# Score buffers of four heads by 256 queries, and the gated layer between the halves of an attention step

## The chip, the cores and the metric

The kernel runs on one core of a Trainium2 chip. The metric is the device time of one execution in microseconds (us); lower is better. Before the change the median of three runs is 2744.95 us (2743.07 to 2747.64).

## The reference, cut to what matters

The input is x, 4 batches of 2048 tokens with 256 features. After a layer norm, two branches are computed from the same normalised x and added to x: causal attention with 16 heads of 16 features, and a gated layer whose inputs and weights are rounded in blocks of 16 to a four-bit float grid.

```
xn  = layernorm(x)
q, k, v = split(xn @ Wqkv.T); 16 heads of 16
att = softmax(mask(q k^T / 4)) v;  attention = att @ Wout.T + bout
gate, y = fp4(xn) @ fp4(w_gate).T, fp4(xn) @ fp4(w_up).T        # 704 wide
layer = fp4(silu(gate) * y) @ fp4(w_down).T
out = x + attention + layer
```

## The kernel before, in words

Four phases run one after the other: weights, projection to q, k and v, row maxima of the scores (so that the softmax needs no maximum later), and `main_phase`, which holds attention and the gated layer. The change lies in `main_phase` alone. Its loop runs over 4 batches; inside, the order of every engine's instructions is written out by hand, and the engines meet by semaphores.

Attention in `main_phase`: a *step* takes one group of 4 heads (`hg`), one chunk of 512 queries (`c`) and one block of 128 keys (`j`). There are 160 steps in a batch. Because of the causal mask a chunk c has 4(c+1) key blocks; its last four lie on the diagonal, where the first 0, 128, 256 or 384 queries see no key of the block (`skip`), and the next 128 are masked by four small matmuls that add -1e30 (L917). So 112 steps of a batch are 512 queries wide, and 16 each are 384, 256 and 128 wide.

In each step TensorE (PE) makes the scores (`scores`, L913) in two halves. Half 0 is heads 0 and 1 with all queries, in the PSUM buffer S0 (128 keys x 2 heads x 512 queries, two banks), half 1 is heads 2 and 3 in S1. A score matmul covers 32 keys, so four of them make a block of 128 keys. ScalarE (ACT) takes the exponential of each half (`exps`, L1060) into `probs`, two buffers per half. Then `values` (L931) multiplies the previous step's exponentials of all four heads with v and adds them up in O, which has one accumulator for even and one for odd chunks. `scores` of a half waits until the previous step's exponential of that half is done (its S buffer is free then); `values` waits for both.

Beside it the gated layer handles one tile of 128 tokens per 10 steps; k is the place of a step in its ten. Its pieces on PE: at k = 0 `down` of the tile before last (18 matmuls, L991) and `x_turn` (two transposes, L944); `gate` at k = 2 and 5, `up` at 3 and 6 (6 matmuls each, L951); `h_turn` at 8 (four transposes) and 9 (two, L981). The first tile of a batch has its pieces two steps later. At k = 1, 4 and 7 there is no piece; such steps are called free below. All these pieces use other PSUM buffers, F0 and F1.

The order around the change: PE issues in a step `scores` half 0, `scores` half 1, `values` of the previous step, then the gated piece. ACT issues both exponentials, then what belongs to the piece: after `x_turn` the copy `xt_hi` (L1085), after `gate` three activations (L1067 to L1070), after `h_turn` the copy `ht_hi` (L1075). VectorE (DVE) follows with `x_low` (L1223), `gate_chunk` (L1229 to L1239), `h_low` (L1254), the rounding steps and, one step after a chunk has ended, `normalise` (L1266 to L1283), which frees O. SyncE loads the next chunk's q (`q_st`) when O is free. GpSimd (POOL) does the blockwise scalings. Every engine works its instructions in this order.

Of the kernel before, what the change touches and what calls it, by code (L numbers as in the profile page):

```python
# [14 lines left out]
P = 128  # L15
# [19 lines left out]
NHG = H // HG  # L35
SLOT = 32
QC = 512
NQC = T // QC
NKB = T // P
PARTS = 3  # L40
# [719 lines left out]
class Step:  # L760


    def __init__(self, n, hg, c, j):
        self.n, self.hg, self.c, self.j = n, hg, c, j
        self.diagonal = j >= c * (QC // P)
        self.skip = max(0, j * P - c * QC)
        self.width = QC - self.skip
        self.first, self.last = j == 0, (j + 1) * P == (c + 1) * QC
        self.chunk = hg * NQC + c


def attention_steps():
    steps = []
    for hg in range(NHG):
        for c in range(NQC):
            for j in range((c + 1) * (QC // P)):
                steps.append(Step(len(steps), hg, c, j))
    return steps


# [14 lines left out]
def main_phase(nc, once, loop_sems, wts, ident, x_rows, bout, out_rows, dram):  # L795
# [1 line left out]
    steps = attention_steps()  # L797
    nsteps = len(steps)
    chunks = NHG * NQC
    last_step = [st.n for st in steps if st.last]  # L800
    tiles = T // P
    per_tile = nsteps // tiles
    assert per_tile == 10
# [5 lines left out]
    with ExitStack() as ctx:  # L809
# [9 lines left out]
        def sems(name):  # L819
            return [sem(f"{name}{p}") for p in range(2)]  # L820
# [2 lines left out]
        q_st, k_st = two("q_st", [P, HG, QC], BF16), two("k_st", [P, HG, T], BF16)  # L823
        ident_bf, future = sb("ident_bf", [P, P], BF16), sb("future", [P, P], BF16)
        v_in, v_sb = sb("v_in", [P, NKB, D]), two("v_sb", [P, NKB, HG * SLOT])
        probs = [two(f"probs{h}_", [P, 2, QC]) for h in range(2)]
        o_turned = sb("o_turned", [P, QC])
        o_rsum = sb("o_rsum", [P, QC // SLOT])
        o_packed = sb("o_packed", [P, T])
        o_heads = sb("o_heads", [P, NHG // 2, T])  # L830
        S = [ps(f"S{h}", [P, 2, QC]) for h in range(2)]
        O = [ps(f"O{c}", [P, QC]) for c in range(2)]

        F = [ps(f"F{f}", [P, 512]) for f in range(2)]
# [14 lines left out]
        group_ld, q_ld, v_ld, v_ready = sems("group_ld"), sems("q_ld"), sem("v_ld"), sem("v_ready")  # L849
        v_slots, k_ones = once("v_slots"), [once(f"k_ones{p}") for p in range(2)]  # L850
        scored, exped = sems("scored"), sems("exped")
        pv_done, o_free, o_norm = sem("pv_done"), sems("o_free"), sem("o_norm")
        norm_ld, xn_made, y_ld, y_init = sem("norm_ld"), sem("xn_made"), sems("y_ld"), sem("y_init")
        x_rs, x_normed, x_rounded, x_ready = sem("x_rs"), sem("x_normed"), sem("x_rounded"), sem("x_ready")
        xt_ps, xt_hi_done, xt_lo_done = sem("xt_ps"), sem("xt_hi_done"), sem("xt_lo_done")
# [9 lines left out]

        def spare(m):

            return S[m % SPARE // 2][:, m % 2, 0:D]

        prime(nc, primed)  # L870
        block = ctx.enter_context(nc.Block())
# [32 lines left out]
        def _(pe):  # L904
            def scores(b, st, half):

                p = st.hg % 2
                pe.wait_ge(exped[half], b * nsteps + st.n + PRIMED)
                if st.n == 0:
                    pe.wait_ge(y_final, b * tiles + PRIMED)  # L910
                for s in (2 * half, 2 * half + 1):
                    for at in quarters():
                        ins = pe.matmul(S[half][at, s % 2, 0:st.width], k_st[p][:, s, st.j * P + at.start:st.j * P + at.stop],  # L913
                                        q_st[st.c % 2][:, s, st.skip:QC], start=True, stop=not st.diagonal)
                    if st.diagonal:
                        for at in quarters():
                            ins = pe.matmul(S[half][at, s % 2, 0:at.stop], ident_bf[:, at], future[:, 0:at.stop],  # L917
                                            start=False, stop=True)
                ins.then_inc(scored[half], 1)

            def values(b, st):

                for half in range(2):
                    pe.wait_ge(exped[half], b * nsteps + st.n + 1 + PRIMED)
                o = O[st.chunk % 2]
                if st.c == 0 and st.first:
                    pe.wait_ge(v_ready, b * NHG + st.hg + 1 + PRIMED)
                if st.first:
                    pe.wait_ge(o_free[st.chunk % 2], b * (chunks // 2) + st.chunk // 2 + PRIMED)
                for s in range(HG):  # L930
                    ins = pe.matmul(o[s * SLOT:(s + 1) * SLOT, st.skip:QC], v_sb[st.hg % 2][:, st.j, s * SLOT:(s + 1) * SLOT],  # L931
                                    probs[s // 2][st.n % 2][:, s % 2, 0:st.width], start=st.first, stop=st.last)
                ins.then_inc(pv_done, 1)

            def x_turn(b, n):
                pe.wait_ge(x_ready, b * tiles + n + 1 + PRIMED)
# [58 lines left out]
            def project(b, m):  # L995
                pe.wait_ge(o_norm, b * (chunks // 2) + (NHG // 2 - 1) * NQC + m // (QC // P) + 1 + PRIMED)
                if m < SPARE:
                    pe.wait_ge(exped[m % SPARE // 2], b * nsteps + nsteps + PRIMED)
                else:
                    pe.wait_ge(y_final, b * tiles + m - SPARE + 1 + PRIMED)  # L1000
                for pair in range(NHG // 2):
                    ins = pe.matmul(spare(m), o_heads[:, pair, m * P:(m + 1) * P], wts["out"][:, pair, :],  # L1002
                                    start=pair == 0, stop=pair == NHG // 2 - 1)
                ins.then_inc(proj_ps, 1)

            pe.wait_ge(consts, 4)
            with pe.Fori(0, B) as b:
                for st in steps:
                    n, k = divmod(st.n, per_tile)
                    op, ch = gated_op(n, k)  # L1010
                    if st.c == 0 and st.first:
                        if st.hg < 2:
                            pe.wait_ge(k_ones[st.hg], 1)
                        pe.wait_ge(group_ld[st.hg % 2], b * (2 * 16 * group_dmas) + 16 * group_dmas * (st.hg // 2 + 1) + PRIMED)
                    if st.first:
                        pe.wait_ge(q_ld[st.c % 2], b * (chunks // 2 * 16 * q_dmas) + 16 * q_dmas * (st.chunk // 2 + 1) + PRIMED)
                    scores(b, st, 0)
                    scores(b, st, 1)
                    if st.n:
                        values(b, steps[st.n - 1])  # L1020
                    if k == 0 and n >= 2:
                        down(b, n - 2)
                    if op == "turn":
                        x_turn(b, n)
                    elif op == "gate":
                        gate(b, n, ch)
                    elif op == "up":
                        up(b, n, ch)
                    elif k in (8, 9) and n >= 1:
                        h_turn(b, n - 1, k - 8)  # L1030
                down(b, tiles - 2)
                values(b, steps[-1])
                for m in range(tiles):
                    if m == FLUSH_TURN:
                        for part in range(2):
                            h_turn(b, tiles - 1, part, flush=True)
                    elif m == FLUSH_DOWN:
                        down(b, tiles - 1)
                    project(b, m)

        @block.scalar
        def _(act):
# [9 lines left out]
                              y[:, first:last, :]).then_inc(y_st if first else y_head_st, 16)  # L1052

            def exps(b, st, half):
                act.wait_ge(scored[half], b * nsteps + st.n + 1 + PRIMED)  # L1055
                if st.n >= 2:
                    act.wait_ge(pv_done, b * nsteps + st.n - 1 + PRIMED)
                else:
                    act.wait_ge(pv_done, b * nsteps + PRIMED)
                act.activation(probs[half][st.n % 2][:, :, 0:st.width], S[half][:, :, 0:st.width], ACT.Exp,  # L1060
                               scale=SCALE).then_inc(exped[half], 1)

            def gate_parts(b, n, ch):
# [13 lines left out]
            with act.Fori(0, B) as b:  # L1077
                for st in steps:
                    n, k = divmod(st.n, per_tile)
                    op, ch = gated_op(n, k)  # L1080
                    exps(b, st, 0)
                    exps(b, st, 1)
                    if op == "turn":
                        act.wait_ge(xt_ps, b * tiles + n + 1 + PRIMED)
                        act.activation(xt_hi[:, :], F[0][:, 0:KD * P], ACT.Copy).then_inc(xt_hi_done, 1)  # L1085
                    elif op == "gate":
                        gate_parts(b, n, ch)
                    elif k in (8, 9) and n >= 1:
                        h_high(b, n - 1, k - 8)
                    if k == 9 and n + HEAD_TILES < tiles:  # L1090
                        if n == 0:
                            act.wait_ge(y_st, b * (16 * (len(STORES) - 1)) + PRIMED)
                        load_tile(b, n + HEAD_TILES)
# [8 lines left out]
        def _(pool):  # L1102
# [26 lines left out]
            def place_v(b, hg):  # L1129

                pool.wait_ge(v_ld, b * 16 + 16 + PRIMED)
                if hg >= 2:
                    pool.wait_ge(pv_done, b * nsteps + last_step[(hg - 1) * NQC - 1] + 1 + PRIMED)
                else:
                    pool.wait_ge(pv_done, b * nsteps + PRIMED)
                pool.sem_inc(aside, 1)
                pool.tensor_copy(v_sb[hg % 2][:, :, :].rearrange("p n (h s) -> p n h s", s=SLOT)[:, :, :, 0:DH],  # L1137
                                 v_in[:, :, hg * HG * DH:(hg + 1) * HG * DH].rearrange("p n (h d) -> p n h d", d=DH)) \
# [39 lines left out]
        def _(dve):  # L1178
# [6 lines left out]
            with dve.Fori(0, B) as b:  # L1185
# [76 lines left out]
                def normalise(chunk):  # L1262

                    hg, c = divmod(chunk, NQC)
                    dve.wait_ge(pv_done, b * nsteps + last_step[chunk] + 1 + PRIMED)
                    dve.transpose(o_turned[:, :], O[chunk % 2][:, :]).then_inc(o_free[chunk % 2], 1)  # L1266
                    dve.wait_ge(o_free[chunk % 2], b * (chunks // 2) + chunk // 2 + 1 + PRIMED)
                    turned = o_turned[:, :].rearrange("p (a s) -> p a s", s=SLOT)
# [132 lines left out]
```

## Time and profile before

| | us |
|---|---|
| span of the profiled execution | 2742.3 |
| its time beside the median of the runs | span 2742.3, runs 2743.07 to 2747.64 (median 2744.95) |
| TensorE busy | 2513.9 (92%) |
| ScalarE busy | 2031.9 (74%) |
| VectorE busy | 1935.2 (71%) |
| GpSimd busy | 723.5 (26%) |
| main loop, one batch | about 435 |

The profiled execution has a span of 2742.3 us from its first to its last instruction; the time of a run also holds what lies around the span, and the median of the runs is 2.65 us above it. Busy times say how long each engine had an instruction at work; matmuls overlap and their ends are modelled, so a PE row of 0.61 us for 8 matmuls can be followed by the next instruction 0.44 us after its start. The `main_phase` loop begins at about 1000 us.

### The profile page before, as it was taken

How to read it: one execution, taken by the hardware profiler on the slowest of the kernel's cores; microseconds unless marked ns; L12 is line 12 of the kernel's file. 1: busy time of each engine (PE TensorE's matmuls, PEld its weight loads, DVE VectorE, ACT ScalarE, POOL GpSimd, SP SyncE). 2: the span in 40 equal slices, each digit the busy share in tenths (PEclk: the TensorE clock that was granted, in tenths of full speed). 3: DMA queues.
4: the chain of work that ended last, by engine and by line, in shares of the span. 5: the costliest groups of instructions: out<-in, count | busy, mean ns of one | idle time of the engine just before them, and what ended most of it. 6: DMA issues, size and time to landing. Idle time of an engine off the chain costs nothing.

```text
span 2742.3 us, 79793 instructions
## 1 busy us (share of the span) xinstructions
PE 2513.9 (92%) x28980; PEld 1370.3 (50%) x28980; DVE 1935.2 (71%) x5533; ACT 2031.9 (74%) x3502; POOL 723.5 (26%) x550
## 2 busy tenths in 40 slices
PE   2995999999999949999999999999999999999999
PEld 1883444444444424554554555545545555454455
DVE  6895999999999936656655656655656555566655
ACT  1564999999999937777758777775777775877775
POOL 3564333334433222212112111211212111212211
PEclk9998999999999979999999999999999999999999
DMA  2685455555555332202222023033122131220200
GB/s 67 237 269 134 70 72 75 75 76 75 74 71 70 48 81 41 49 26 40 48 80 47 26 36 52 22 67 76 23 48 41 26 77 49 42 48 24 42 25 32
DMA packets 118706, 177.08 MB, mean 65 GB/s; under 512 B 25648, under 2 KB 95024, under 8 KB 117808
## 3 DMA queue, kind: packets, MB, share of 16 engines
q1 hardware_dynamic: 97392, 147.33, 28.5%
q10 hardware_dynamic: 16576, 15.73, 2.2%
q0 software_dynamic: 4352, 8.92, 1.1%
q8 instruction: 237, 3.88, 0.7%
q14 instruction: 149, 1.22, 0.2%
HBM read 129.37 MB, written 42.53 MB: 63 GB/s over the span
## 4 chain that ended last, share of the span: by engine, by line
PE 52%; ACT 5%; issue 4%; DMA 1%; SPq 1%; DVE 0%; ACTq 0%; POOL 0%; DVEq 0%; POOLq 0%
PE S L913 16%; PE O L931 14%; PE F L951 10%; PE F L991 5%; ACT probs L1060 5%; PE F L981 2%; PE S L1002 2%; PE S L917 2%; SPq L528 1%; DMA y<-in_L_attn_x_dram 1%; PE F L944 1%; DMA q_st<-s_shift 0%; DVE o_turned L1266 0%; ACTq L1055 0%; ACT xt_hi L1085 0%
## 5 line engine op out<-in xcount | busy, mean ns | idle before, releaser
L1060 ACT ACTIVATE probs<-S 128x1024 f32<-128x1024 f32 (+3 forms) x1280 | 1065.7, 899 | 219.4 <-PE S L913 83.9
L913 PE MATMUL S<-q_st,k_st 128*32 128x512 bf16 (+3 forms) x10240 | 671.4, 352 | 102.0 <-ACT probs L1060 56.4
L730 ACT ACTIVATE m_excess<-m_DIFF 128x512 f32<-128x512 f32 (+7 forms) x1536 | 647.1, 472 | 87.3 <-PE m_DIFF L690 42.5
L748 DVE CUSTOM_DVE_ANT_0 m_excess<-m_S,m_excess 128x512 f32<-128x512 f32 (+7 forms) x1536 | 700.5, 530 | 11.0 <-PE m_S L690 9.3
L931 PE MATMUL O<-probs,v_sb 128*32 128x512 f32 (+3 forms) x5120 | 608.7, 532 | 2.0 <-POOL v_sb L1137 2.0
L688 PE MATMUL m_S<-m_k,m_q 128*128 128x512 bf16 (+7 forms) x1536 | 482.1, 324 | 26.7 <-DVE m_row_max L748 17.4
L688 PE MATMUL m_DIFF<-m_k,m_q_diff 128*128 128x512 bf16 (+7 forms) x1536 | 476.9, 318 | 29.6 <-DMA m_q_diff<-s_q 29.3
L913 PEld LDWEIGHTS S<-q_st,k_st 128*32 128x32 bf16 x10240 | 242.6, 95 | 457.2 <-ACT probs L1060 250.8
L632 POOL TENSOR_TENSOR m_q_diff<-m_zero,m_q 48x4096 bf16<-48x4096 bf16 x32 | 224.4, 7013 | 427.8 <-DMA m_q<-s_q 417.1
L688 PEld LDWEIGHTS m_S<-m_k,m_q 128*128 128x128 bf16 x1536 | 147.9, 96 | 276.8 <-DVE m_row_max L748 196.1
L1254 DVE TENSOR_TENSOR ht_lo<-F,ht_hi 128x512 fp32r<-128x512 f32 (+1 forms) x128 | 71.1, 558 | 231.4 <-ACT ht_hi L1075 231.4
L917 PE MATMUL S<-future,ident_bf 128*32 128x32 bf16 (+3 forms) x4096 | 218.0, 201 | 0.2
L1120 POOL TENSOR_TENSOR h_norm<-gated,h_rscale 128x704 f32<-128x704 f32 x64 | 89.0, 1390 | 429.9 <-DVE h_rscale L1196 429.9
L931 PEld LDWEIGHTS O<-probs,v_sb 128*32 128x32 f32 x5120 | 157.0, 111 | 84.0 <-issue 2.3
L690 PE MATMUL m_S<-m_future,m_ident 128*128 128x64 bf16 x1024 | 197.0, 193 | 0.0
L690 PE MATMUL m_DIFF<-m_future,m_ident 128*128 128x64 bf16 x1024 | 196.5, 193 | 0.0
L1105 POOL TENSOR_TENSOR x_norm<-xn,x_rscale 128x256 f32<-128x256 f32 x64 | 48.3, 755 | 546.6 <-DVE x_rscale L1196 546.6
L688 PEld LDWEIGHTS m_DIFF<-m_k,m_q_diff 128*128 128x128 bf16 x1536 | 150.5, 98 | 72.7 <-issue 30.3
L1229 DVE TENSOR_SCALAR tanh<-tanh 128x352 int32<-128x352 int32 x128 | 71.6, 559 | 154.3 <-ACT decay L1070 154.2
L1260 DVE TENSOR_TENSOR y<-F,y 128x256 f32<-128x256 f32 x64 | 27.1, 424 | 170.9 <-PE F L991 170.9
L917 PEld LDWEIGHTS S<-future,ident_bf 128*32 128x32 bf16 x4096 | 145.0, 97 | 3.4 <-issue 2.8
L1126 POOL TENSOR_TENSOR h_fp<-h_norm,h_scale 128x704 f32<-128x704 f32 x64 | 89.0, 1390 | 190.1 <-DVE h_norm L1206 190.1
(163 smaller groups left out, 4149.7 us busy)
## 6 DMA issues: line engine op xcount, KB each, us to landing
k_st<-s_k SPq DMA_DIRECT2D x96, 256.0 KB, 8.6
q_st<-s_q SPq DMA_DIRECT2D x384, 64.0 KB
s_q<-a_part SPq DMA_DIRECT2D x48, 256.0 KB, 3.0
s_k<-a_part SPq DMA_DIRECT2D x48, 256.0 KB, 2.2
m_q<-s_q SPq DMA_DIRECT2D x96, 128.0 KB, 3.8
m_k<-s_k SPq DMA_DIRECT2D x96, 128.0 KB, 6.6
m_q_diff<-s_q SPq DMA_DIRECT2D x96, 128.0 KB, 8.1
m_k<-s_k SPq DMA_DIRECT2D x96, 124.0 KB, 5.2
```

What stands on the lines that cost most here:

```text
L632: pool.tensor_tensor(q_diff[p][rows, :, :], zero[rows, 0:1].unsqueeze(2).to_broadcast([MAX_ROWS, MAX_LOAD, T]), q_st[p][rows, :, :], ALU.s ...
L688: ins = pe.matmul(out[:, 0:keys], q[:, h % MAX_LOAD, i * P:(i + 1) * P], of, start=True, stop=mask is None)
L690: ins = pe.matmul(out[:, keys - PAIR:keys], ident_bf[:, :], mask, start=False, stop=True)
L730: act.activation(excess[u % MAX_EXCESS][:, 0:keys // 2], DIFF[u % MAX_BUFS][:, 0:keys // 2], ACT.Relu) \
L748: dve.tensor_tensor_reduce(larger, S[u % MAX_BUFS][:, 0:keys // 2], larger, 1.0, -3e38, ALU.add, ALU.max, column).then_inc(reduced[u % MAX ...
L913: ins = pe.matmul(S[half][at, s % 2, 0:st.width], k_st[p][:, s, st.j * P + at.start:st.j * P + at.stop], q_st[st.c % 2][:, s, st.skip:QC], ...
L917: ins = pe.matmul(S[half][at, s % 2, 0:at.stop], ident_bf[:, at], future[:, 0:at.stop], start=False, stop=True)
L931: ins = pe.matmul(o[s * SLOT:(s + 1) * SLOT, st.skip:QC], v_sb[st.hg % 2][:, st.j, s * SLOT:(s + 1) * SLOT], probs[s // 2][st.n % 2][:, s ...
L951: ins = pe.matmul(F[f][:, 0:ICH], m[:, kk * P:(kk + 1) * P], w[:, kk, ch * ICH:(ch + 1) * ICH], start=k == 0, stop=k == len(terms) - 1)
L991: ins = pe.matmul(F[1][:, 0:D], h[:, m * P:(m + 1) * P], w[:, m, :], start=k == 0, stop=k == len(terms) - 1)
L1060: act.activation(probs[half][st.n % 2][:, :, 0:st.width], S[half][:, :, 0:st.width], ACT.Exp, scale=SCALE).then_inc(exped[half], 1)
L1120: pool.tensor_tensor(fp4_blocks(h_norm[:, :]), fp4_blocks(gated[n % 2][:, :]), per_block(h_rscale[:, :], hb), ALU.mult).then_inc(h_normed, 1)
```

## The change

A half is now a half of the queries instead of a half of the heads: half 0 is queries 0 to 255 of the chunk for all four heads, half 1 queries 256 to 511, and S and `probs` have the shape 4 heads x 256 queries. A score matmul is 256 queries wide instead of 512, and there are 16 of them per half instead of 8. On the diagonal the halves differ: with skip 128, half 0 is 128 queries wide; with skip 256 or 384 half 0 holds nothing and is left out on all engines. The mask matmuls go only to the half on the diagonal. `values` is split the same way, so each half needs the exponentials of its own half only, and `pv_done` becomes two semaphores. PE's order in a step becomes: `scores` half 0, `values` half 0 of the previous step, the gated layer's piece, `scores` half 1, `values` half 1 of the previous step. ACT's order, both exponentials and then the piece's work, stays, and so do DVE's, POOL's and SyncE's. `normalise` and the placing of v wait for half 1's `pv_done`.

```diff
+class QPart:
+    def __init__(self, half, skip):
+        self.lo = min(QH, max(0, skip - half * QH))
+        self.width = QH - self.lo
+        self.live = self.width > 0
+        self.masked = skip // QH == half
+        self.queries = slice(half * QH + self.lo, (half + 1) * QH)
...
-        probs = [two(f"probs{h}_", [P, 2, QC]) for h in range(2)]
+        probs = [two(f"probs{h}_", [P, HG, QH]) for h in range(2)]
-        S = [ps(f"S{h}", [P, 2, QC]) for h in range(2)]
+        S = [ps(f"S{h}", [P, HG, QH]) for h in range(2)]
...
             def scores(b, st, half):
-                pe.wait_ge(exped[half], b * nsteps + st.n + PRIMED)
+                pe.wait_ge(exped[half], b * nparts[half] + part.at + PRIMED)
...
-                for s in (2 * half, 2 * half + 1):
+                for s in range(HG):
                     for at in quarters():
-                        ins = pe.matmul(S[half][at, s % 2, 0:st.width], k_st[p][:, s, st.j * P + at.start:st.j * P + at.stop],
-                                        q_st[st.c % 2][:, s, st.skip:QC], start=True, stop=not st.diagonal)
+                        ins = pe.matmul(S[half][at, s, 0:part.width], k_st[p][:, s, st.j * P + at.start:st.j * P + at.stop],
+                                        q_st[st.c % 2][:, s, part.queries], start=s % 2 == 0, stop=not masked,
+                                        skip_group_check=True)
...
-            def values(b, st):
-                for half in range(2):
-                    pe.wait_ge(exped[half], b * nsteps + st.n + 1 + PRIMED)
+            def values(b, st, half):
+                pe.wait_ge(exped[half], b * nparts[half] + part.at + 1 + PRIMED)
...
                 for s in range(HG):
-                    ins = pe.matmul(o[s * SLOT:(s + 1) * SLOT, st.skip:QC], v_sb[st.hg % 2][:, st.j, s * SLOT:(s + 1) * SLOT],
-                                    probs[s // 2][st.n % 2][:, s % 2, 0:st.width], start=st.first, stop=st.last)
-                ins.then_inc(pv_done, 1)
+                    ins = pe.matmul(o[s * SLOT:(s + 1) * SLOT, part.queries], v_sb[st.hg % 2][:, st.j, s * SLOT:(s + 1) * SLOT],
+                                    probs[half][part.at % 2][:, s, 0:part.width], start=st.first and half == 0,
+                                    stop=st.last or (half == 0 and half0_last[st.n]), skip_group_check=True)
+                ins.then_inc(pv_done[half], 1)
...
-                    scores(b, st, 0)
-                    scores(b, st, 1)
-                    if st.n:
-                        values(b, steps[st.n - 1])
-                    if k == 0 and n >= 2:
-                        down(b, n - 2)
...
+                    for half in range(2):
+                        if st.parts[half].live:
+                            scores(b, st, half)
+                        if st.n and steps[st.n - 1].parts[half].live:
+                            values(b, steps[st.n - 1], half)
+                        if half == 0:
+                            gated_layer(b, n, k)
...
-                    exps(b, st, 0)
-                    exps(b, st, 1)
+                    for half in range(2):
+                        if st.parts[half].live:
+                            exps(b, st, half)
```

`gated_layer(b, n, k)` holds the calls of `down`, `x_turn`, `gate`, `up` and `h_turn` that stood at the end of the step.

## Rows read from the trace of the kernel before

**Rows 1.** Page, part 1: busy time, share and instructions of each engine.
```profile
PE 2513.9 (92%) x28980; PEld 1370.3 (50%) x28980; DVE 1935.2 (71%) x5533; ACT 2031.9 (74%) x3502; POOL 723.5 (26%) x550
```
**Rows 2.** Stretches by window: length, busy us (instructions) by engine, clock, DMA share, GB/s.
```profile
1050.65:1485.76 435.11, 416.35 (x5729) 225.19 (x5729) 256.76 (x536) 320.54 (x465) 82.35 (x84) 1.00 0.23 46
...
2715.00:2718.00 3.00, 3.00 (x88) 1.87 (x84) 0.82 (x4) 2.25 (x5) 1.39 (x1) 1.00 0.00 0
```
**Rows 3.** Waits of the main phase: waiter, releaser, total us, times, longest us.
```profile
PE S L913 <- ACT probs L1060: 56.4, 155, 2.6
PE S L913 <- DMA q_st<-s_shift: 39.5, 7, 35.6
PEld F L991 <- DVE ht_lo L1254: 25.6, 32, 1.2
PEld F L951 <- DVE silu L1235: 8.4, 10, 0.8
```
**Rows 4.** Timeline from k = 7 on: start, length, instruction, count, [idle before].
```profile
1276.66 3.77 ACT L1060 ACTIVATE probs<-S 128x1024 f32<-128x1024 f32 x4 [0.52 <-PE S L913]
...
1277.73 0.61 PE L913 MATMUL S<-q_st,k_st 128*32 128x512 bf16 x8
...
1278.65 0.61 PE L913 MATMUL S<-q_st,k_st 128*32 128x512 bf16 x8 [0.30 <-ACT probs L1060]
1279.09 1.03 PE L931 MATMUL O<-probs,v_sb 128*32 128x512 f32 x8
1280.05 0.66 PE L981 MATMUL F<-ident,h_fp 128*128 128x128 f32 x4
1280.64 1.05 PE L913 MATMUL S<-q_st,k_st 128*32 128x512 bf16 x16
1280.74 0.60 ACT L1075 ACTIVATE ht_hi<-F 128x512 fp32r<-128x512 f32 x1 [0.32 <-PE F L981]
1281.31 1.94 ACT L1060 ACTIVATE probs<-S 128x1024 f32<-128x1024 f32 x2
...
1281.51 1.03 PE L931 MATMUL O<-probs,v_sb 128*32 128x512 f32 x8
1282.47 0.44 PE L981 MATMUL F<-ident,h_fp 128*128 128x128 f32 x2
1282.84 1.07 PE L913 MATMUL S<-q_st,k_st 128*32 128x512 bf16 x16
...
1283.13 0.39 ACT L1075 ACTIVATE ht_hi<-F 128x256 fp32r<-128x256 f32 x1
1283.55 0.42 DVE L1254 TENSOR_TENSOR ht_lo<-F,ht_hi 128x256 fp32r<-128x256 f32 x1 [1.49 <-ACT ht_hi L1075]
...
1283.74 1.03 PE L931 MATMUL O<-probs,v_sb 128*32 128x512 f32 x8
1284.70 0.39 PE L991 MATMUL F<-w_down_hi,ht_hi 128*128 128x256 f32 x1
...
1287.18 1.05 PE L913 MATMUL S<-q_st,k_st 128*32 128x512 bf16 x16
...
1287.85 1.03 ACT L1060 ACTIVATE probs<-S 128x1024 f32<-128x1024 f32 x1 [0.18 <-PE S L913]
```
**Rows 5.** Timeline of a step with a gated piece (k = 2), PE alone.
```profile
1186.43 1.03 PE L931 MATMUL O<-probs,v_sb 128*32 128x512 f32 x8
...
1187.39 0.43 PE L951 MATMUL F<-w_gate_hi,xt_hi 128*128 128x352 f32 x1
...
1188.55 1.05 PE L913 MATMUL S<-q_st,k_st 128*32 128x512 bf16 x16
```
**Rows 6.** Timeline of the first tile of a head group: DVE's chain and `gate`.
```profile
1209.72 0.43 DVE L1223 TENSOR_TENSOR xt_lo<-F,xt_hi 128x256 fp32r<-128x256 f32 x1 [0.21 <-ACT xt_hi L1085]
...
1218.78 0.53 DVE L1235 SCALAR_TENSOR_TENSOR silu<-F,decay 128x352 f32<-128x352 f32 x1
...
1220.30 0.43 PE L951 MATMUL F<-w_gate_hi,xt_hi 128*128 128x352 f32 x1
```
**Rows 7.** Groups of instructions by form, main phase: busy us, mean ns | idle before.
```profile
L1060 ACT ACTIVATE probs<-S 128x512 f32<-128x512 f32 x128 | 69.8, 595 | 17.1 <-PE S L917 11.8
```

More of the change, by code:

```diff
@@ L37 @@
 QC = 512
+QH = QC // 2
 NQC = T // QC
@@ L769, in __init__ @@
         self.chunk = hg * NQC + c
+        self.parts = [QPart(half, self.skip) for half in range(2)]
+class QPart:
[5 more added lines that the diff above has]
+        self.queries = slice(half * QH + self.lo, (half + 1) * QH)
+        self.at = None
 def attention_steps():
@@ L777, in attention_steps @@
                 steps.append(Step(len(steps), hg, c, j))
+    for half in range(2):
+        live = [st.parts[half] for st in steps if st.parts[half].live]
+        for at, part in enumerate(live):
+            part.at = at
     return steps
@@ L799, in main_phase @@
     chunks = NHG * NQC
-    last_step = [st.n for st in steps if st.last]
+    nparts = [sum(st.parts[half].live for st in steps) for half in range(2)]
+    last_part = [st.parts[1].at for st in steps if st.last]
+    half0_last = [not steps[st.n + 1].parts[0].live for st in steps[:-1]] + [True]
     tiles = T // P
@@ L851, in main_phase @@
         scored, exped = sems("scored"), sems("exped")
-        pv_done, o_free, o_norm = sem("pv_done"), sems("o_free"), sem("o_norm")
+        pv_done, o_free, o_norm = sems("pv_done"), sems("o_free"), sem("o_norm")
         norm_ld, xn_made, y_ld, y_init = sem("norm_ld"), sem("xn_made"), sems("y_ld"), sem("y_init")
@@ L866, in spare @@
         def spare(m):
-            return S[m % SPARE // 2][:, m % 2, 0:D]
+            return S[m % SPARE // 2][:, m % 2 * 2, :]
         prime(nc, primed)
@@ L905, in scores @@
             def scores(b, st, half):
-                p = st.hg % 2
-                pe.wait_ge(exped[half], b * nsteps + st.n + PRIMED)
+                p, part = st.hg % 2, st.parts[half]
+                pe.wait_ge(exped[half], b * nparts[half] + part.at + PRIMED)
                 if st.n == 0:
                     pe.wait_ge(y_final, b * tiles + PRIMED)
-                for s in (2 * half, 2 * half + 1):
+                masked = st.diagonal and part.masked
+                for s in range(HG):
@@ L912, in scores @@
                     for at in quarters():
-                        ins = pe.matmul(S[half][at, s % 2, 0:st.width], k_st[p][:, s, st.j * P + at.start:st.j * P + at.stop],
-                                        q_st[st.c % 2][:, s, st.skip:QC], start=True, stop=not st.diagonal)
-                    if st.diagonal:
+                        ins = pe.matmul(S[half][at, s, 0:part.width], k_st[p][:, s, st.j * P + at.start:st.j * P + at.stop],
+                                        q_st[st.c % 2][:, s, part.queries], start=s % 2 == 0, stop=not masked,
+                                        skip_group_check=True)
@@ L916, in scores @@
+                if masked:
+                    for s in range(HG):
                         for at in quarters():
-                            ins = pe.matmul(S[half][at, s % 2, 0:at.stop], ident_bf[:, at], future[:, 0:at.stop],
-                                            start=False, stop=True)
+                            ins = pe.matmul(S[half][at, s, 0:at.stop], ident_bf[:, at], future[:, 0:at.stop],
+                                            start=False, stop=True, skip_group_check=True)
@@ L919, in scores @@
                 ins.then_inc(scored[half], 1)
-            def values(b, st):
-                for half in range(2):
-                    pe.wait_ge(exped[half], b * nsteps + st.n + 1 + PRIMED)
+            def values(b, st, half):
+                part = st.parts[half]
+                pe.wait_ge(exped[half], b * nparts[half] + part.at + 1 + PRIMED)
                 o = O[st.chunk % 2]
-                if st.c == 0 and st.first:
+                if st.c == 0 and st.first and half == 0:
                     pe.wait_ge(v_ready, b * NHG + st.hg + 1 + PRIMED)
-                if st.first:
+                if st.first and half == 0:
@@ L997, in project @@
                 if m < SPARE:
-                    pe.wait_ge(exped[m % SPARE // 2], b * nsteps + nsteps + PRIMED)
+                    pe.wait_ge(exped[m % SPARE // 2], (b + 1) * nparts[m % SPARE // 2] + PRIMED)
                 else:
@@ L1004, in project, with gated_layer @@
                 ins.then_inc(proj_ps, 1)
+            def gated_layer(b, n, k):
+                op, ch = gated_op(n, k)
+                if k == 0 and n >= 2:
+                    down(b, n - 2)
+                if op == "turn":
+                    x_turn(b, n)
+                elif op == "gate":
+                    gate(b, n, ch)
+                elif op == "up":
+                    up(b, n, ch)
+                elif k in (8, 9) and n >= 1:
+                    h_turn(b, n - 1, k - 8)
             pe.wait_ge(consts, 4)
@@ L1009, in _ @@
                     n, k = divmod(st.n, per_tile)
-                    op, ch = gated_op(n, k)
                     if st.c == 0 and st.first:
@@ L1016, in _ @@
                         pe.wait_ge(q_ld[st.c % 2], b * (chunks // 2 * 16 * q_dmas) + 16 * q_dmas * (st.chunk // 2 + 1) + PRIMED)
-                    scores(b, st, 0)
-                    scores(b, st, 1)
-                    if st.n:
-                        values(b, steps[st.n - 1])
-                    if k == 0 and n >= 2:
-                        down(b, n - 2)
[L1023 to L1030, printed above, removed]
+                    for half in range(2):
[5 more added lines that the diff above has]
+                            gated_layer(b, n, k)
                 down(b, tiles - 2)
-                values(b, steps[-1])
+                values(b, steps[-1], 1)
                 for m in range(tiles):
@@ L1054, in exps @@
             def exps(b, st, half):
-                act.wait_ge(scored[half], b * nsteps + st.n + 1 + PRIMED)
-                if st.n >= 2:
-                    act.wait_ge(pv_done, b * nsteps + st.n - 1 + PRIMED)
-                else:
-                    act.wait_ge(pv_done, b * nsteps + PRIMED)
-                act.activation(probs[half][st.n % 2][:, :, 0:st.width], S[half][:, :, 0:st.width], ACT.Exp,
+                part = st.parts[half]
+                act.wait_ge(scored[half], b * nparts[half] + part.at + 1 + PRIMED)
+                if part.at >= 2:
+                    act.wait_ge(pv_done[half], b * nparts[half] + part.at - 1 + PRIMED)
+                else:
+                    act.wait_ge(pv_done[half], b * nparts[half] + PRIMED)
+                act.activation(probs[half][part.at % 2][:, :, 0:part.width], S[half][:, :, 0:part.width], ACT.Exp,
                                scale=SCALE).then_inc(exped[half], 1)
@@ L1080, in _ @@
                     op, ch = gated_op(n, k)
-                    exps(b, st, 0)
-                    exps(b, st, 1)
+                    for half in range(2):
+                        if st.parts[half].live:
+                            exps(b, st, half)
                     if op == "turn":
@@ L1132, in place_v @@
                 if hg >= 2:
-                    pool.wait_ge(pv_done, b * nsteps + last_step[(hg - 1) * NQC - 1] + 1 + PRIMED)
+                    pool.wait_ge(pv_done[1], b * nparts[1] + last_part[(hg - 1) * NQC - 1] + 1 + PRIMED)
                 else:
-                    pool.wait_ge(pv_done, b * nsteps + PRIMED)
+                    pool.wait_ge(pv_done[1], b * nparts[1] + PRIMED)
                 pool.sem_inc(aside, 1)
@@ L1264, in normalise @@
                     hg, c = divmod(chunk, NQC)
-                    dve.wait_ge(pv_done, b * nsteps + last_step[chunk] + 1 + PRIMED)
+                    dve.wait_ge(pv_done[1], b * nparts[1] + last_part[chunk] + 1 + PRIMED)
                     dve.transpose(o_turned[:, :], O[chunk % 2][:, :]).then_inc(o_free[chunk % 2], 1)
```

## The prediction

> **What bounds the kernel now.** I read the page's busy times first: PE is busy 92% of the span, ACT 74% [rows 1]. Then the windows of the main phase, since an average over phases hides what one stage is bound by: a batch takes 435.1 us, in which PE has an instruction at work for 416.4 us and ACT for 320.5, at a granted clock of 1.00 [rows 2]. So the main loop is PE's, and a change that leaves PE the same work can win only PE's waits. The view of the waits prices them. `scores` waits for an exponential 155 times, 56.4 us in all [rows 3]. A row of 8 score matmuls lasts 0.61 us while `values` starts 0.44 us after it [rows 4], so each wait hides 0.17 us more than its row says: 56.4 + 155 x 0.17 = 83 us, or 1.3 us for each of the 64 tiles of ten steps. The timeline shows where: in a free step PE feeds 8 score matmuls at 1277.73, is done at 1278.17 and starts the other half at 1278.65, a wait of 0.48 us [rows 4]. PE needs 0.44 + 0.44 + 0.86 us = 1.74 us there, ACT two exponentials at a spacing of (3.77 - 1.03) / 3 = 0.91 us, 1.83 us [rows 4], and the tight alternation adds to it. Smaller are the waits of `down` for `ht_lo` (25.6 us) and of `gate` for `silu` (8.4 us) [rows 3].
>
> **The change part by part.** *Matmuls of 256 queries.* Of 320 halves in a batch 288 stay live, so score matmuls go from 160 x 16 = 2560 to 288 x 16 = 4608 and those of `values` (8 instructions a step, now 8 a half) from 1280 to 2304: PE's 5729 pairs of weight load and matmul in a batch [rows 2] become 8801. The columns fed stay the same. Nothing in the trace shows a full step with 48 narrow pairs in 1.74 us (36 ns each); the densest 3 us hold 88 matmuls, 34 ns each [rows 2], and a whole batch 76 ns each. I take the dense row, which is nearest in kind (narrow diagonal scores), hence no cost; the other end is a rival below.
>
> *Switches.* PE goes from `scores` to `values` and back twice as often. One such switch shows as 0.44 - 0.427 (two matmuls deep of 512 columns at 2.4 GHz) = 0.013 us [rows 4]; the other end is the switch from `values` to the transposes, 0.96 - 0.853 = 0.107 us [rows 4]. Scores and values have the same tile form (128*32), so I take 0.015 us, between nothing and that end (which would be 137 us in all): two more per step, 0.03 x 160 = 4.8 us a batch, of which half falls into waits that exist anyway: +2.4 us. The switches to and from the gated pieces stay as many.
>
> *Exponentials.* Where half 0 is dead, one exponential replaces two: 1.03 us instead of two of 0.595 us, spaced 0.48 us [rows 7]. That is 0.05 us for 32 steps a batch on ACT, which has 115 us free in a batch [rows 2]: nothing.
>
> *Score waits in free steps.* Let u = 0 be the end of `up` at k = 3 after the change. PE: S1 to 0.43, O1 to 0.86, S0 of k = 4 to 1.28, O0 to 1.71. ACT starts 0.24 us after a half's feed ends (1287.18 + 0.43 to 1287.85) [rows 4]: exponential (3,1) at 0.67, (4,0) at 1.58. S1 of k = 4 needs (3,1) to end, 1.70 + 0.05: it waits 0.04 us; the next S0 needs (4,0), 2.61 + 0.05 against 2.60: 0.06 us. So 0.48 becomes 0.1, about twice a tile. At k = 1 the copy `xt_hi` stands between and 0.3 remain. Gain so far 0.9 us a tile. Against it, two steps in a row with half 1 alone lose the second buffer: S1 waits 0.24 + 1.03 + 0.05 = 1.32 us after the S1 before it, and between lie only `values` of 0.43 to 1.0 us and perhaps a piece: 0.3 to 0.9 us at three of the four chunk ends of a head group (the first chunk's steps hold long pieces), 0.4 us a tile. Net -0.5 us, -8 us a batch.
>
> *`down` moved ahead of the second half.* This is where I see the loss. Let t = 0 be the end of S1's feed at k = 8. `h_turn`'s copies stand in ACT's queue behind the exponentials, and those now wait for an S1 issued after the piece. ACT: exponential (8,1) at 0.24; copy `ht_hi` 0 at 1.15 (takes 0.57 of the queue, 1280.74 to 1281.31); (9,0) at 1.72; (9,1) at 2.63; copy `ht_hi` 1 at 3.54 to 3.93; `ht_lo` at 3.97 to 4.39 [rows 4]; `down` may start at 4.43. PE: O1 0.43, S0 and O0 to 1.28, `h_turn` 1 (1282.84 - 1281.51 - 0.85 = 0.48) to 1.76, S1, O1 to 2.62; S0 of k = 0 needs (9,0) to end at 2.75, so 2.80 to 3.22; O0 to 3.65; the switch, 3.76 [rows 4]. So `down` waits 0.67 us. Before, from the same point PE had a whole `values`, `h_turn` 0 and two more halves to do, and the trace shows `ht_lo` done at 1283.97 and `down` at 1284.70, 0.73 us to spare [rows 4]. Where k = 0 has half 1 alone (one tile in four) S0 is missing and the wait is 1.4 us. Mean 0.88 us, 14 times a batch: +12.3 us. It stands on the path, since PE works in order and nothing covers it.
>
> *`gate` of the second chunk in the first tile of a head group.* DVE's chain from `x_low` to `silu` takes 1209.72 to 1219.31, and `gate` followed at 1220.30, 0.99 us to spare [rows 6]. After the change the copy `xt_hi` queues behind exponential (0,1): 0.43 + 0.24 + 0.91 us after the piece instead of 0.10, so `x_low` is 1.5 us later, and `gate` comes half a step (0.86 us) earlier in PE's order: 0.99 - 1.5 - 0.86 = -1.4, of which 0.3 us lies in other waits of this tile. +1.1 us, three times a batch: +3.3 us. `normalise` follows `x_low` on DVE, so O comes free and SyncE's q loads start 1.5 us later too; those waits are short now (39.5 us, of which one start-up wait is 35.6 [rows 3]). The `gate` wait behind them covers it; without that cover it would cost 12 x 1.5 = 18 us in all. The other pieces keep over 1 us of slack, and a gated piece costs PE the same in its new place (1187.39 - 0.11 to 1188.55, 1.27 us [rows 5]).
>
> *Sum.* 2.4 - 8 + 12.3 + 3.3 = +10 us a batch, +40 us in four. The profiled execution would have a span of 2782 us; the median of the runs lies 2.65 us above the span before: 2785 us.
>
> **The rivals.** *ACT runs ahead (faster).* With the piece between the halves ACT has both buffers' work offered earlier. If it is one exponential (0.91 us) ahead of my recurrence at k = 8, `ht_lo` is ready before PE reaches `down`, and the score waits go whole: -83 us, + 10 us of switches, + 13 us of `gate`, about 2685 us, and up to 2735 us where only part of it holds. The point is whether ACT idles before (8,1). For it speaks that ACT has a quarter of its time free [rows 2]; against it that the piece now delays S1, which (8,1) needs. *The waits only change places (same).* The wait at `down` lets ACT catch up, and the k = 1 wait and the tails of the chunks vanish for it: 0.3 + 0.4 us of 0.88 us a tile come back, and the sum is within 5 us of nothing. Against it: my count of the free steps already has ACT caught up after the piece. *PE's issue becomes the bound (much slower).* If a pair needs 42 ns, above the densest row's 34 and below the batch's 76 [rows 2], a full free step takes 48 x 0.042 = 2.02 us instead of 1.9, and a diagonal step with 64 pairs 2.7 us instead of 1.9; with 8 of the first and 3 free ones of the second in the 40 steps of a head group that is 3.4 us, 16 times: 55 us more, 2840 us. The Trainium skill ("TensorE: Matmul & The Clock Gate", section "Wait — 56ns, not 53.3ns?") says that with hardware decode off the sequencer spends about 62 ns on a MATMUL. By that rule 48 matmuls would take 2.98 us, the kernel would lose some 6 us a tile and end near 3130 us, as an estimate from that page; the 88 matmuls in 3 us disagree with it, since at 62 ns there would be 48, and I give it 1 in 100, inside this rival's chance.
>
> **How the numbers follow.** Forecast 0.60; issue bound 0.08; waits only change places 0.10; ACT ahead 0.22. A difference under 0.2% (5.5 us) cannot be told from none here. So slower 0.68, same 0.10, faster 0.22. The forecast's own range is 2757 to 2825: the `down` wait between 0.4 and 1.4 us a tile, the switches between 0 and 0.03 us. The range for 8 in 10 takes in the nearer half of the faster case and the lower part of the issue bound: 2712 to 2838 us.
>
> **What would show it.** Right: a wait of `down`'s first weight load for `ht_lo` of 40 to 60 us in all instead of 25.6, score waits in free steps near 0.1 us, waits of the first `gate` of a chunk for `silu` above 8.4 us, PE's batch near 445 us. Wrong: `ht_lo` done before `values` half 0 at k = 0 ends; score rows with gaps that no engine releases (issue), or narrow score matmuls that feed slower than 0.43 us for 16.

## The result, and the profile after

The changed kernel takes 2845.86 us (2838.78 to 2848.70, 4 runs) against 2745.73 us, a ratio of 1.036 [1.0347, 1.0373]: 100 us slower. The direction was forecast, the size was not: 40 us were, and the time lies above the range. The profiled execution has a span of 2837.1 us, 94.8 us more than before. The page's first part, beside [rows 1]:

```profile
PE 2534.2 (89%) x41268; PEld 1686.7 (59%) x41268; DVE 1936.2 (68%) x5533; ACT 2015.9 (71%) x3374; POOL 725.8 (26%) x550
```

PE has 12288 pairs more, 3072 a batch as counted, and yet only 20 us more busy time. So some 75 us of the loss is PE standing still. The waits of the main phase say where; `issue` stands for idle time that no engine and no DMA ends by a semaphore (columns as in [rows 3]; L934 and L940 are now scores and mask, L1015 is `down`, L975 `gate` and `up`):

```profile
PEld F L1015 <- DVE ht_lo L1285: 53.6, 52, 1.5
...
PE S L934 <- issue: 37.3, 14, 4.5
PE F L1015 <- DVE ht_lo L1285: 34.8, 52, 1.2
PE S L934 <- ACT probs L1090: 32.0, 66, 0.7
...
PE S L940 <- issue: 17.2, 4, 4.8
PEld F L975 <- DVE silu L1266: 16.6, 28, 1.4
```

Three of these lines go as forecast: the score waits fall from 155 to 66 [rows 3], the wait of `down` for `ht_lo` doubles, that of `gate` for `silu` doubles. The two lines with `issue` are new: 18 times PE stands for 1.5 to 4.8 us with no releaser in the profile, 54.4 us in all (single rows above 1 us; before there are 2, 3.2 us). Fourteen of the 18 fall into the middle of a group of scores or masks. The timeline around one of them:

```profile
1272.22 0.62 PE L934 MATMUL S<-q_st,k_st 128*32 128x256 bf16 x16
1272.67 0.21 PE L940 MATMUL S<-future,ident_bf 128*32 128x32 bf16 x3
...
1277.09 0.37 PE L940 MATMUL S<-future,ident_bf 128*32 128x128 bf16 x10 [4.21 <-issue]
```

The three mask matmuls before and the ten after the gap belong to one group with no semaphore between them: PE had nothing to wait for but its instructions. The stretches around it by window (columns as in [rows 2]):

```profile
1260.90:1272.90 12.00, 11.98 (x253) 8.04 (x253) 5.30 (x12) 10.51 (x14) 2.70 (x3) 1.00 0.97 131
1272.90:1277.10 4.20, 0.01 (x2) 0.00 (x2) 0.42 (x1) 0.46 (x2) 0.00 (x0) 0.87 0.50 57
1278.50:1282.50 4.00, 4.00 (x20) 4.00 (x20) 0.00 (x0) 0.24 (x1) 0.00 (x0) 0.50 0.02 4
```

SyncE issues the six k loads of the next head group (256 KB each) in one go at 1260.93; the 16 DMA engines are then busy 0.97 of the time. PE works through 253 more pairs at full pace and stops. The last line shows a second price: after 4.2 us of nothing the granted clock is 0.50, that is 1.2 GHz, through `down`. The chain of waits has that block twice, behind the gap and in the next tile (start, us, line, count):

```profile
1272.88 4.21 issue
...
1278.53 4.14 PE F L1015 x18
1306.24 2.33 PE F L1015 x18
```

The same stretch before, the six k loads running too, holds half as many pairs:

```profile
1245.00:1257.00 12.00, 11.70 (x134) 4.96 (x130) 5.28 (x12) 10.27 (x15) 2.69 (x3) 1.00 0.94 130
```

This gives two theories. *Supply*: PE's instructions come by DMA too. The page's list of queues has one of kind instruction, before and after (packets, MB, share of the engines):

```profile
q8 instruction: 237, 3.88, 0.7%
q8 instruction: 330, 5.41, 0.9%
```

It moves 1.53 MB more for PE's 24576 instructions more (a pair is two), some 62 bytes each. PE now uses them up faster than they arrive while a k load fills the engines, stands, and loses its clock. The trace shows this directly. These are the queues that moved packets from 1262.0 to 1274.0 us, with no packet of q8 among them, and the line of q8 from 1274.0 to 1277.1 us:

```profile
q1 hardware_dynamic: 465, 1.54, 98.0%
q10 hardware_dynamic: 31, 0.03, 2.6%
...
q8 instruction: 1, 0.02, 3.4%
```

That one packet lands at 1275.76 us, and PE goes on 1.3 us later. At all 18 gaps a packet of q8 lands 1.3 to 2.1 us before PE goes on.

*Order*: the loss is the forecast's, `down` waiting for `ht_lo` and the smaller waits, only larger. In the experiments the kernel before was run beside each; its median was 2745.97 to 2746.34 us.

### The profile page after: what moved, and what is told of

It reads as the page before. It is cut to its first block, busy times and chain, and to the rows that moved or that the text cites. A ratio compares the mean times of both kernels' runs of the same rounds, so it can differ in the third digit from the quotient of the medians.

```text
span 2837.1 us, 104594 instructions
## 1 busy us (share of the span) xinstructions
PE 2534.2 (89%) x41268; PEld 1686.7 (59%) x41268; DVE 1936.2 (68%) x5533; ACT 2015.9 (71%) x3374; POOL 725.8 (26%) x550
## 4 chain that ended last, share of the span: by engine, by line
PE 49%; issue 6%; ACT 5%; DVE 3%; SPq 1%; DMA 1%; ACTq 1%; POOL 0%; DVEq 0%; POOLq 0%
PE S L934 16%; PE O L954 13%; PE F L975 9%; PE F L1015 6%; ACT probs L1090 4%; PE S L1026 2%; PE F L1005 2%; PE S L940 1%; SPq L529 1%; DVE ht_lo L1285 1%; ACT ht_hi L1105 1%; DMA y<-in_L_attn_x_dram 1%; PE F L968 1%; DMA q_st<-s_shift 0%; ACTq L1076 0%
## 5 line engine op out<-in xcount | busy, mean ns | idle before, releaser
L1090 ACT ACTIVATE probs<-S 128x1024 f32<-128x1024 f32 (+1 forms) x1152 | 1084.3, 984 | 571.0 <-PE S L934 311.4
L934 PE MATMUL S<-q_st,k_st 128*32 128x256 bf16 (+1 forms) x18432 | 692.5, 270 | 121.6 <-DMA q_st<-s_shift 47.8
L954 PE MATMUL O<-probs,v_sb 128*32 128x256 f32 (+1 forms) x9216 | 697.9, 372 | 5.9 <-POOL v_sb L1168 3.7
L934 PEld LDWEIGHTS S<-q_st,k_st 128*32 128x32 bf16 x18432 | 418.3, 96 | 397.2 <-ACT probs L1090 171.9
L689 PE MATMUL m_S<-m_k,m_q 128*128 128x512 bf16 (+7 forms) x1536 | 482.9, 324 | 26.7 <-DVE m_row_max L749 17.4
L954 PEld LDWEIGHTS O<-probs,v_sb 128*32 128x32 f32 x9216 | 277.8, 111 | 21.1 <-ACT probs L1090 6.7
L1260 DVE TENSOR_SCALAR tanh<-tanh 128x352 int32<-128x352 int32 x128 | 59.6, 466 | 159.5 <-ACT decay L1100 157.7
L1015 PE MATMUL F<-w_down_hi,ht_hi 128*128 128x256 f32 x384 | 118.7, 309 | 34.8 <-DVE ht_lo L1285 34.8
L691 PEld LDWEIGHTS m_DIFF<-m_future,m_ident 128*128 128x128 bf16 x1024 | 100.5, 98 | 61.2 <-issue 0.8
```

Of the source, the lines that this page charges most:

```text
L689: ins = pe.matmul(out[:, 0:keys], q[:, h % MAX_LOAD, i * P:(i + 1) * P], of, start=True, stop=mask is None)
L691: ins = pe.matmul(out[:, keys - PAIR:keys], ident_bf[:, :], mask, start=False, stop=True)
L934: ins = pe.matmul(S[half][at, s, 0:part.width], k_st[p][:, s, st.j * P + at.start:st.j * P + at.stop], q_st[st.c % 2][:, s, part.queries], ...
L954: ins = pe.matmul(o[s * SLOT:(s + 1) * SLOT, part.queries], v_sb[st.hg % 2][:, st.j, s * SLOT:(s + 1) * SLOT], probs[half][part.at % 2][:, ...
L1015: ins = pe.matmul(F[1][:, 0:D], h[:, m * P:(m + 1) * P], w[:, m, :], start=k == 0, stop=k == len(terms) - 1)
L1090: act.activation(probs[half][part.at % 2][:, :, 0:part.width], S[half][:, :, 0:part.width], ACT.Exp, scale=SCALE).then_inc(exped[half], 1)
```

## The experiments

**1. k loads one by one** (e1_paced_k).

```diff
-load_stack(sp, k_st[p][:, :, :], dram["k"], K_STACK, hg * HG, HG, ...)
+if hg == 0: load_stack(...)                       # as before
+else:
+    for at, part in enumerate(K_STACK):
+        sp.wait_ge(pv_done[1], b * nparts[1] + (hg - 1) * (nsteps // NHG) + 14 + 4 * at + PRIMED)
+        load_stack(sp, k_st[p][at * DH:(at + 1) * DH, :, :], dram["k"], [part], hg * HG, HG, ...)
```

> The changed kernel with the six k loads of head groups 1 to 3 let go one by one, four steps apart, instead of all at once; PE's instructions and their order stay as they are. Supply theory (PE runs out of instructions while the k loads fill the DMA engines, 18 stalls of 1.5 to 4.8 us, 54 us in all, and its clock falls after them): the stalls in the middle of head groups 0 to 2 go, some 10 of 18 remain at most at the head group whose load is not paced and at the batch ends; 35 to 60 us faster than the changed kernel, 2785 to 2810 us. Order theory (the loss is the wait of down for ht_lo and the other waits of the new order, the idle without a releaser being a by-product): within 10 us of the changed kernel, 2835 to 2855 us, and the wait of down stays near 50 us.

Measured: 2797.25 us, ratio to before 1.0179 [1.0162, 1.0196], 49 us faster than the changed kernel. Of the 18 gaps 6 are left, 17.4 us: three in the last head group of a batch, in which the unpaced load of the next batch runs, and three at batch starts. Supply holds for about half of the loss.

**2. `down` and `x_turn` behind the second half** (e2_down_last).

```diff
-if half == 0:
+if half == (1 if k == 0 else 0):
     gated_layer(b, n, k)
```

> The changed kernel with down and x_turn (k = 0) back behind the second half of their step; the other pieces stay between the halves, and the k loads are as in the changed kernel. Order theory: the wait of down for ht_lo (53.6 us on the weight load) falls below 10 us, and the kernel is 45 to 65 us faster, 2780 to 2800 us. Supply theory: the stalls without a releaser stay at 45 to 60 us, and what is gained is at most the wait itself less what the stalls had hidden, 20 to 50 us: 2795 to 2825 us. If the wait was covered by the stalls: no change.

Measured: 2805.03 us, ratio 1.0214 [1.0197, 1.0231], 41 us faster than the changed kernel. The wait for `ht_lo` falls to 11.7 us, the gaps stay (60.5 us). The time lies above what the order theory alone gave (2780 to 2800 us) and within what supply left to this edit. The order accounts for a part of its own.

**3. The kernel before with its matmuls halved** (e3_before_halved).

```diff
+for lo, hi in spans(st):          # [skip, 256) and [256, 512), where not empty
     for at in quarters():
-        pe.matmul(S[half][at, s % 2, 0:st.width], ..., q_st[st.c % 2][:, s, st.skip:QC], ...)
+        pe.matmul(S[half][at, s % 2, lo - st.skip:hi - st.skip], ..., q_st[st.c % 2][:, s, lo:hi], ...)
```

The lines are shortened; the start flags follow the pieces. `values` is cut in the same way.

> The kernel before, in its own order and with its own buffers of two heads by 512 queries, but every score matmul and every matmul of values cut in two at query 256, so that PE has as many instructions as the changed kernel. Supply theory: stalls without a releaser appear near the k loads, 40 to 60 us in all instead of 3, the clock falls after them, and the kernel is 45 to 75 us slower than the kernel before, 2790 to 2820 us. Order theory: the same columns are fed and no wait is added, so within 15 us of the kernel before, 2740 to 2760 us.

Measured: 2830.97 us, ratio 1.0296 [1.0275, 1.0317]: 85 us slower than before, above what I expected of supply, and with nothing changed but the count of PE's instructions. There are 19 gaps, 65.6 us. The window from the issue of one k load to the stop of PE, and the gap that follows:

```profile
1258.30:1270.60 12.30, 12.01 (x243) 7.82 (x232) 5.26 (x12) 10.52 (x15) 2.69 (x3) 1.00 0.97 129
```
```profile
1274.77 0.40 PE L920 MATMUL S<-q_st,k_st 128*32 128x256 bf16 x3 [4.16 <-issue]
```

Here 243 pairs pass between the start of the load and the stop, in another order and other buffers. The figure is not the same at every gap: behind k loads, from the landing of the last packet of q8 to the stop, PE works through 197 to 247 pairs in the changed kernel and 187 to 256 in this one. The kernel before has used 134 in the 12 us of its load, and none of its k loads is followed by such a gap.

**4. Both edits** (e4_paced_down_last).

> Both edits together: the changed kernel with the paced k loads and with down and x_turn behind the second half. If both theories hold and add up: 2845 - 50 - 55 = 2740 us, 2715 to 2760 us, about level with the kernel before or some 10 us faster, with stalls of one head group in four left. Supply theory alone: as the paced kernel, 2785 to 2810 us. Order theory alone: as the kernel with down last, 2780 to 2800 us.

Measured: 2745.81 us, ratio 0.9997 [0.9987, 1.0006], 100 us faster than the changed kernel; the two alone gave 49 and 41. Together they undo the whole loss, some 10 us more than the sum of the two. Each alone left more of the other's price: with run 1 the wait of `down` rose from 53.6 to 60.7 us, with run 2 the gaps from 54.4 to 60.5. 7 gaps (20.2 us) are left.

**5. The kernel before with the k loads one by one** (e5_before_paced, the edit of run 1 alone).

> The kernel before with the k loads of head groups 1 to 3 let go one by one, and nothing else. Supply theory: before has only 3 us of stalls without a releaser, so there is nothing to win: within 6 us of the kernel before, 2740 to 2752 us. If instead the k loads cost through the DMA engines themselves (q arriving late, a port), it gains here as well: 20 us or more faster.

Measured: 2744.70 us, ratio 0.9996 [0.9987, 1.0005]. Spreading the loads wins nothing in the kernel before; the burst costs only a kernel that needs its instructions faster.

**6. All k loads one by one, `down` last** (e6_all_paced_down_last). The load of head group 0 gets a semaphore of its own, which VectorE raises at the same six steps of the last head group, so that the next batch's k comes one by one too.

> The kernel with paced k loads and down last, and now the k load of head group 0 of the next batch is paced too. Supply theory: the three stalls of about 4 us in the last head group of a batch go, with the slow clock behind them 15 to 25 us: 2720 to 2733 us, 0.5 to 0.9% faster than the kernel before; the stalls at the batch starts stay. If the rest of the loss is elsewhere: 2740 to 2750 us.

Measured: 2732.34 us, ratio 0.9956 [0.9942, 0.9970]: faster than the kernel before. 6 gaps (13.5 us) are left, all at batch starts.

**7. All pieces behind the second half** (e7_all_paced_pieces_last: run 6 with `if half == 1`).

> As the kernel with all k loads paced, but all gated pieces stand behind the second half of their step (scores, values, scores, values, piece). Order theory, by the same working as in the prediction: with down out of the way, it makes next to no difference whether the other pieces stand between the halves, since what saves the score waits is values standing between the two scores: within 8 us of the kernel with down alone last. If the place between the halves is what saves the waits: 20 to 40 us slower than that, 2745 to 2770 us.

Measured: 2728.69 us, ratio 0.9938 [0.9924, 0.9952], the fastest of all; 4 us from run 6, too close to call one better. So the place between the halves wins nothing. Its waits:

```profile
PE S L945 <- ACT probs L1101: 38.8, 86, 0.5
...
PEld F L1026 <- DVE ht_lo L1297: 4.7, 4, 1.2
```

**8. PE's order of before in the new buffers** (e8_paced_old_order, k loads as in run 1).

```diff
 for half in range(2):
     if st.parts[half].live:
         scores(b, st, half)
+for half in range(2):
     if st.n and steps[st.n - 1].parts[half].live:
         values(b, steps[st.n - 1], half)
-    if half == 0:
-        gated_layer(b, n, k)
+gated_layer(b, n, k)
```

> The changed kernel's buffers and matmuls with PE's order of before (both scores, both values, then the piece), k loads of head groups 1 to 3 paced. Order theory: the score waits of before come back (56 us in 155 waits then, 32 now) and the tails of the chunks, where half 1 stands alone, still wait: 30 to 50 us slower than the kernel with paced loads and down last, 2775 to 2795 us. If the order of scores and values is of no account: 2740 to 2755 us.

Measured: 2783.57 us, ratio 1.0139 [1.0123, 1.0155], 38 us slower than run 4 with about the same gaps (21.6 us). So the buffers by queries win nothing without the order of scores and values. The score waits are back:

```profile
PE S L940 <- ACT probs L1096: 60.7, 188, 0.5
```

**9. The halved kernel before with k loads one by one** (e9_before_halved_paced, run 3 with the edit of run 1).

> The kernel before with every score and values matmul cut in two at query 256, as in the halved run (85 us slower than before, 65.6 us of stalls without a releaser), now with the k loads of head groups 1 to 3 paced. Supply theory: only the stalls of one head group in four and of the batch starts stay, 17 to 22 us with 5 to 10 us of slow clock behind them: 2762 to 2785 us. If twice the matmuls cost PE time in themselves (switches, narrow feeding): above 2800 us.

Measured: 2770.35 us, ratio 1.0077 [1.0060, 1.0094]. 61 of the 85 us are gone by moving loads alone; 23.4 us of gaps are left, 20 more than before has. That leaves 4 us for the clock behind them and for the narrow matmuls themselves, or some 11 us if the score waits, 7 us shorter here by their row (49.0 against 56.4), are counted against them.

**10. The changed kernel, all k loads one by one** (e10_all_paced).

> The changed kernel, its order untouched, with the k loads of all head groups paced, so that the supply of instructions is out of the way and only the new order and buffers are left. Order theory: what the prediction worked out for them, 40 us over the kernel before, 2785 us (2772 to 2798); the wait of down for ht_lo stays near 60 us on the weight load. Supply theory alone (order costs nothing): 2735 to 2755 us.

Measured: 2791.46 us, ratio 1.0161 [1.0144, 1.0178]: 45 us over the kernel before. This is the changed order and buffers with the supply nearly out of the way (12.9 us of gaps, at batch starts), and the wait that the forecast is built on is there, beside a longer one for q:

```profile
PEld F L1026 <- DVE ht_lo L1297: 60.7, 60, 1.5
PE S L945 <- DMA q_st<-s_shift: 51.8, 13, 35.5
PE F L1026 <- DVE ht_lo L1297: 38.0, 60, 1.2
```

In the same ten microseconds in which the changed kernel ran into its gap (DMA share 0.97), the engines are at 0.23:

```profile
1262.00:1272.00 10.00, 9.62 (x214) 6.85 (x210) 1.81 (x4) 6.79 (x11) 2.08 (x2) 1.00 0.23 43
```

## Why the prediction was wrong

The loss has two parts: 45 us of order and buffers (run 10 against before) and 54 us of supply (the changed kernel against run 10).

The step that failed is the first of the change, "Matmuls of 256 queries": 8801 pairs a batch instead of 5729, "hence no cost". It was priced by a stretch of 3 us at 34 ns a pair [rows 2], in which the DMA share is 0.00. That row shows how fast PE takes instructions that are there, and for that it was right: 16 narrow score matmuls feed in 0.44 us, as 8 wide ones did (first to next row below, from a free step after the change).

```profile
1298.09 0.61 PE L934 MATMUL S<-q_st,k_st 128*32 128x256 bf16 x16
...
1298.52 0.60 PE L954 MATMUL O<-probs,v_sb 128*32 128x256 f32 x8
1298.96 0.62 PE L934 MATMUL S<-q_st,k_st 128*32 128x256 bf16 x16
```

It says nothing of how fast they come while a load fills the DMA engines. The forecast put that at nothing; it measured 54 us. The gaps shrink by 54.4 - 12.9 = 41.5 us, and the seven blocks of `down` that ran slow (3.34 to 4.21 us from first to last matmul instead of 2.33) account for 10 us more; the rest I have not split. Score rows with gaps that no engine releases were among the forecast's own signs of being wrong, and they came. The issue rival named a number near the truth (55 us, 2840 us) by another mechanism, a price on every pair; the runs show next to no price on a pair (some 11 us for 12288 pairs by run 9) and a stop at 18 places. That its number was near is luck; I gave it 0.08. That the chip fetches PE's instructions through the DMA engines was to be read from the profile before: the queue of kind instruction stands on the page, and I did not ask what shares its engines. The Trainium skill ("Runtime: NRT & Kernel Launch", section "Instruction fetch mechanics") says that a sequencer fetches its instructions in 16 KiB blocks over its own DMA queue, and that crossing a block's border is mostly hidden. The trace agrees with the block (3.88 MB in 237 packets) and not with the hiding, once a load keeps the engines at 0.97.

What the other steps came to:

- `down` ahead of the second half: 0.67 us worked out for a tile with full steps at its end; in the trace after, such a wait reads 0.60 us. The sum was 49 us. PE stands 3.7 us for `ht_lo` before (4 waits) and 38.0 us in run 10 (60); with 0.17 us hidden in each of 56 more waits that is 44 us. Right. Moving the piece back (run 10 to run 6) gives 59 us, but that edit moves `x_turn` too: `down`'s weight load then waits 19.1 us instead of 60.7, q 42.0 instead of 51.8.
- Score waits: 0.5 us a tile fewer, 32 us, was worked out. By the rows, 83 us become 32.0 + 66 x 0.17 = 43 us, 40 us fewer. Right.
- `gate` waiting for `silu`: 13 us expected; the row rises by 8 us. Right in kind; the 1.1 us each was too much.
- q arriving later, behind `normalise`: put at nothing, since the wait of `gate` was to cover it; 18 us without that cover. The wait rises from 39.5 us [rows 3] to 51.8 in run 10, by 12 us. Wrong: the cover did not hold.
- Switches: 10 us expected. The rows above show 0.43 to 0.44 us a half and leave at most 0.015 us for one; no run has them alone.
- The sum of these, 40 us, stands against 45 us in run 10. By the rows 44 for `down`, 8 for `gate`, 12 for q and 10 for the gaps left at batch starts, less 40 of score waits, give 34 us; the other 11, in which the switches lie, are not split. That 40 and 45 are so close is in part luck, since score waits gave more and q cost more than worked out.

The faster rival fell: ACT was not ahead, since the piece delays the half that ACT waits for. Its exponentials wait for scores as follows before, in run 10, and in run 7 with the pieces behind the second half:

```profile
ACT probs L1060 <- PE S L913: 83.9, 144, 2.1
ACT probs L1101 <- PE S L945: 293.6, 296, 3.0
ACT probs L1101 <- PE S L945: 109.9, 214, 5.2
```

The rival that waits only change places fell by runs 4 and 6: with `down` and `x_turn` moved back the time falls by 51 and 59 us, more than the wait of `down` alone.

## What to carry to other kernels

An edit that multiplies an engine's instructions at equal work should be checked against the supply of instructions: look at how many of them the engine uses while the largest burst of loads runs, not at the densest stretch. If a load is needed only tens of microseconds later, its parts can go one by one; here that cost the kernel before nothing (run 5) and freed the engines for the instruction stream. And before a producer's piece is moved ahead in one queue, follow its consumers' queues: here the copy behind the next exponential set the time, not the piece.

## What the runs showed of the hardware

PE stopped for want of instructions in a straight run of matmuls, 4.2 us at one gap. While a k load kept the DMA engines at 0.97, no instruction packet came for 12 us; PE worked through 253 pairs of weight load and matmul from the start of that load (243 in run 3), stood, and went on 1.3 us after the next packet had landed. The granted clock of the 4 us of dense matmuls behind the gap was 0.50. I had expected neither.
